# Three heads' diagonal blocks solved in the attention's slots in place of the keys' stage

### What is the reference?

```python
q = l2norm(q) * DK ** (-0.5)
k = l2norm(k)
...
def step(S, inp):
    qt, kt, vt, gt, bt = inp
    S = S * jnp.exp(gt)[..., None, None]
    pred = jnp.einsum('bhk,bhkv->bhv', kt, S)
    u = (vt - pred) * bt[..., None]
    S = S + jnp.einsum('bhk,bhv->bhkv', kt, u)
    o = jnp.einsum('bhk,bhkv->bhv', S, qt)
    return (S, o)
_, oT = jax.lax.scan(step, S0, (qT, kT, vT, gT, bT))
```

### What does the change do?

Heads 13, 14 and 15 leave the keys' stage after the fifth preparing instruction: their decayed blocks are stored in a new DRAM tensor, and nothing of them is inverted or turned there. In the attention a head at a time is loaded again. In slots 1, 19 and 37 VectorE makes the start of the inverse, in 15 slots from 2, 20 and 38 on it does two of the 30 steps in each, between the gate and `den`; in slots 17, 35 and 53 ScalarE turns the result. The two forms are stored in slots 17 and 18, 35 and 36, 53 and 54; head 13's are first loaded in slot 51. Room in SBUF comes from `ap`, whose masked products keep 64 columns where they had 128.

```diff
+LATE = ((13, 1), (14, 1), (15, 1))
+LATE_PAIRS = QUAD - 2
...
+    SOLVED = len(GROUPED) - 2
+    LATE_PREP = 5
...
+    prep_of = lambda k: PREP * min(k, SOLVED) + LATE_PREP * max(0, k - SOLVED)
...
+                def store_prepared(k):
+                    h, n = first_of[k], GROUPED[k]
+                    sp.wait_ge(prep, prep_of(k + 1))
+                    heads = K[:, ring_of(h):ring_of(h) + n, :, :].rearrange("p h j i -> p h (j i)")
+                    sp.dma_start(m.late_dram[L][h - LATE[0][0]:h - LATE[0][0] + n].rearrange("h p n -> p h n"),
+                                 heads).then_inc(late_out, 16)
...
-                    if k + 1 == len(GROUPED) or behind[k + 1] + 7 > SLOTS:
+                    if k >= SOLVED:
+                        store_prepared(k)
+                    elif behind[k + 1] + 7 > SLOTS:
                         store_blocks(k)
+                sp.wait_ge(late_out, 16 * (len(GROUPED) - SOLVED))
                 for par in range(2):
-                    groups = len(range(par, len(GROUPED), 2))
+                    groups = len(range(par, SOLVED, 2))
                     sp.wait_ge(k_out[par], 16 * SLOTS // 2)
                     sp.wait_ge(t_out[par], 16 * groups)
-                sp.wait_ge(tt_out, 16 * len(GROUPED))
+                sp.wait_ge(tt_out, 16 * SOLVED)
...
-                transpose_blocks(len(GROUPED) - 2)
-                transpose_blocks(len(GROUPED) - 1)
...
+                        dve.wait_ge(solve, STEPS * min(k, SOLVED))
...
+                    if k >= SOLVED:
+                        dve.wait_ge(prep, prep_of(k + 1))
+                        continue
...
-        ap = sb("ap", [P, 2, GROUPS, BATCH, 2, P])
+        ap = sb("ap", [P, 2, GROUPS, BATCH, HALF + P])
...
+        LATE_INIT, LATE_SOLVE, LATE_TURN = (1, 19, 37), ((2, 2), (20, 2), (38, 2)), ((17,), (35,), (53,))
...
+                def load_prepared(k):
+                    n = LATE[k][1]
+                    sp.dma_start(late_k[:, 0:n, :, :].rearrange("p h j i -> p h (j i)"),
+                                 m.late_dram[L][k:k + 1].rearrange("h p n -> p h n")).then_inc(late_in, 16)
+
+                def store_solved(k):
+                    h, n = LATE[k]
+                    sp.wait_ge(late_solve, 2 * LATE_PAIRS * (k + 1))
+                    sp.dma_start(m.t_dram[L][h:h + n].rearrange("h p i c -> p h (i c)"),
+                                 late_t[:, 0:n, :, :].rearrange("p h i c -> p h (i c)")).then_inc(late_t_out, 16)
+
+                def store_turned(h):
+                    sp.wait_ge(late_turned, h - LATE[0][0] + 1)
+                    sp.dma_start(m.tt_dram[L][h].rearrange("q p i c -> (q p) (i c)"),
+                                 late_tt[QUAD:, :, :].rearrange("p i c -> p (i c)")).then_inc(late_tt_out, 16)
+
+                def late_transfers(it):
+                    for k, (h, n) in enumerate(LATE):
+                        if it == LATE_TURN[k][0]:
+                            store_solved(k)
+                        for j in range(n):
+                            if it == LATE_TURN[k][j] + 1:
+                                store_turned(h + j)
+                        if k > 0 and it == LATE_INIT[k] - 2:
+                            load_prepared(k)
+
+                load_prepared(0)
...
+                        for k, (lh, n) in enumerate(LATE):
+                            if following(h, c) == (lh, 0):
+                                sp.wait_ge(late_t_out, 16 * (k + 1))
+                                sp.wait_ge(late_tt_out, 16 * (lh + n - LATE[0][0]))
                         load_blocks(*following(h, c))
+                    late_transfers(4 * h + c)
...
+                def turn_late(k, j):
+                    done = LATE[k][0] + j - LATE[0][0]
+                    act.wait_ge(late_solve, 2 * LATE_PAIRS * (k + 1))
+                    if done > 0:
+                        act.wait_ge(late_tt_out, 16 * done)
+                    nc.scalar.activation(late_tt[:, :, :], late_t[:, j, :, :].rearrange("p i c -> p c i"),
+                                         ACT.Copy).then_inc(late_turned, 1)
...
+                    for k, (lh, n) in enumerate(LATE):
+                        for j in range(n):
+                            if it == LATE_TURN[k][j]:
+                                turn_late(k, j)
...
+                def late_work(it):
+                    for k, (h, n) in enumerate(LATE):
+                        begin, pairs = LATE_SOLVE[k]
+                        if it == LATE_INIT[k]:
+                            prepare_late(k, n)
+                        for j in range(1, LATE_PAIRS + 1):
+                            if it == begin + (j - 1) // pairs:
+                                solve_late(k, n, j)
+
+                def prepare_late(k, n):
+                    dve.wait_ge(late_in, 16 * (k + 1))
+                    if k > 0:
+                        dve.wait_ge(late_t_out, 16 * k)
+                        dve.wait_ge(late_turned, LATE[k][0] - LATE[0][0])
+                    nc.vector.tensor_scalar(late_t[:, 0:n, :, :], late_k[:, 0:n, :, :].rearrange("p h j i -> p h i j"),
+                                            -1.0, None, ALU.mult).then_inc(late_init, 1)
+                    dve.wait_ge(late_init, 2 * k + 1)
+                    ones = late_t[:, 0:n, :, :].rearrange("p h i j -> p h (i j)")[:, :, 0:QUAD * QUAD:QUAD + 1]
+                    nc.vector.memset(ones, 1.0).then_inc(late_init, 1)
+
+                def solve_late(k, n, j):
+                    done = 2 * (LATE_PAIRS * k + j - 1)
+                    Kk, t = late_k[:, 0:n, :, :], late_t[:, 0:n, :, :]
+                    below = QUAD - 1 - j
+                    prod = late_step[:, 0:n, 0:below * j].rearrange("p h (i c) -> p h i c", c=j)
+                    if j == 1:
+                        dve.wait_ge(late_init, 2 * (k + 1))
+                    if done > 0:
+                        dve.wait_ge(late_solve, done)
+                    nc.vector.tensor_tensor(prod, bcast(Kk[:, :, j, j + 1:], 3, j), bcast(t[:, :, j, 0:j], 2, below),
+                                            ALU.mult).then_inc(late_solve, 1)
+                    dve.wait_ge(late_solve, done + 1)
+                    nc.vector.tensor_tensor(t[:, :, j + 1:, 0:j], t[:, :, j + 1:, 0:j], prod,
+                                            ALU.subtract).then_inc(late_solve, 1)
...
+                    late_work(it)
                     for g in range(GROUPS):
```

More of the change, by code:

```diff
@@ L329, in key_blocks @@
             "gains_ok", "lane_cleared", "prep", "solve", "tt_ok", "minus_ok"))
-        k_out, t_out, tt_out = by_parity("k_out"), by_parity("t_out"), sem("tt_out")
+        k_out, t_out, tt_out, late_out = by_parity("k_out"), by_parity("t_out"), sem("tt_out"), sem("late_out")
         kk_out = [sem(f"kk_out_{i}") for i in range(RINGK)]
@@ L595, in _ @@
                     nc.vector.tensor_scalar(n2[:, 0:size, :], diagonal(Kk), NORM_EPS, None, ALU.add).then_inc(prep, 1)
-                    dve.wait_ge(prep, PREP * k + 1)
+                    dve.wait_ge(prep, prep_of(k) + 1)
                     nc.vector.reciprocal(rn2[:, 0:size, :], n2[:, 0:size, :]).then_inc(prep, 1)
-                    dve.wait_ge(prep, PREP * k + 2)
+                    dve.wait_ge(prep, prep_of(k) + 2)
                     nc.vector.tensor_tensor(diagonal(diag[:, 0:size, :, :]), rn2[:, 0:size, :], beta[:, heads, :],
                                             ALU.mult).then_inc(prep, 1)
-                    dve.wait_ge(prep, PREP * k + 3)
+                    dve.wait_ge(prep, prep_of(k) + 3)
                     dve.wait_ge(gains_ok, last_of[k] + 1)
                     if k >= 1:
-                        dve.wait_ge(solve, STEPS * k)
+                        dve.wait_ge(solve, STEPS * min(k, SOLVED))
                     every = lambda t: t.rearrange("p h i j -> p (h i j)")
@@ L607, in _ @@
                                                  every(diag[:, 0:size, :, :]), 0.0, ALU.mult, ALU.add).then_inc(prep, 1)
-                    dve.wait_ge(prep, PREP * k + 4)
+                    dve.wait_ge(prep, prep_of(k) + 4)
                     nc.vector.tensor_tensor(Kk, Kk, decay[:, 0:size, :, :], ALU.mult).then_inc(prep, 1)
+                    if k >= SOLVED:
+                        dve.wait_ge(prep, prep_of(k + 1))
+                        continue
                     dve.wait_ge(prep, PREP * k + 5)
@@ L693, in delta_attention @@
         ss_o = sb("ss_o", [P, GROUPS, BATCH])
+        late_k = sb("late_k", [P, 1, QUAD, QUAD])
+        late_t = sb("late_t", [P, 1, QUAD, QUAD])
+        late_tt = sb("late_tt", [P, QUAD, QUAD])
+        late_step = sb("late_step", [P, 1, (QUAD // 2) * (QUAD // 2 - 1)])
         den = sb("den", [P, GROUPS, BATCH])
@@ L728, in delta_attention @@
         qd_ok, fac_ok = pair("qd_ok"), pair("fac_ok")
+        late_in, late_init, late_solve, late_turned, late_t_out, late_tt_out = (sem(x) for x in (
```

(12 more changed lines are left out.)

### Where does the old version spend its time?

How to read it: one execution, slowest core, us unless ns; L and a number is a source line. 1 busy time by engine, 2 the same in 40 slices (tenths; PEclk the granted TensorE clock), 3 DMA queues, 4 the chain that set the end, 5 groups by cost and what they waited for, 6 DMA issues and landing times. The chain is left out here.

```text
span 4773.0 us, 93590 instructions
## 1 busy us (share of the span) xinstructions
PE 4393.9 (92%) x32596; PEld 3619.4 (76%) x32596; DVE 3868.8 (81%) x8126; ACT 3005.2 (63%) x9834; POOL 1009.3 (21%) x1252
## 2 busy tenths in 40 slices
PE   5899948999999999999959999299999999999998
PEld 3578736888888888888845877288888888888887
DVE  5938987888888888888851599788888888888887
ACT  1146636777777777777721666267777776767675
POOL 0014421122221212212100344021212122221211
PEclk8999978999999999999979999599999999999999
DMA  1035642232222223223210556222322222322222
GB/s 57 16 96 172 185 129 87 83 85 77 83 80 83 80 78 83 78 82 89 65 31 7 148 176 194 88 80 81 86 77 80 77 83 77 83 79 83 73 83 66
DMA packets 580414, 422.57 MB, mean 89 GB/s; under 512 B 392808, under 2 KB 476312, under 8 KB 579502
## 3 DMA queue, kind: packets, MB, share of 16 engines
q1 hardware_dynamic: 563566, 408.20, 29.4%
q0 software_dynamic: 16384, 8.42, 1.0%
HBM read 296.24 MB, written 120.16 MB: 87 GB/s over the span
## 5 line engine op out<-in xcount | busy, mean ns | idle before, releaser
L1232 DVE SCALAR_TENSOR_TENSOR conv_l<-mix_l,taps_l,conv_l 128x512 f32<-128x512 f32 x1152 | 869.1, 764 | 62.7 <-ACT conv_l L1051 21.9
L854 PE MATMUL pj_l<-x_high,w_high_l 128*128 128x512 f32 x1280 | 574.5, 449 | 160.5 <-ACT w_high_l L1060 160.5
L1435 POOL TENSOR_TENSOR fac_l<-den_l,powers 128x4 f32<-128x4 f32 x256 | 258.5, 1012 | 1622.5 <-DVE den_l L1356 1621.1
L1198 ACT ACTIVATE Z_l<-gb_l 128x128 f32<-128x128 f32 x1024 | 266.6, 288 | 433.1 <-PE gb_l L1014 433.0
L854 PE MATMUL pj_l<-x_high,w_low_l 128*128 128x512 f32 x1280 | 519.7, 406 | 2.6
L854 PE MATMUL pj_l<-x_low,w_high_l 128*128 128x512 f32 x1280 | 514.0, 402 | 0.0
L637 POOL DMA_DIRECT2D own_dram<-key_kkS_l x512 | 296.0, 585 | 925.5 <-ACT key_kkS_l L509 915.2
L1023 PE MATMUL gb_l<-wo_l,gT_l 128*128 128x256 f32 x2048 | 480.0, 384 | 0.0
L1023 PEld LDWEIGHTS gb_l<-wo_l,gT_l 128*128 128x128 f32 x2048 | 372.6, 190 | 69.7 <-ACT Z_l L1198 25.6
L1366 DVE SCALAR_TENSOR_TENSOR x<-gb_l,fac_l,x 128x256 f32<-128x256 f32 x1024 | 412.9, 476 | 13.6 <-POOL fac_l L1435 4.0
L854 PEld LDWEIGHTS pj_l<-x_high,w_high_l 128*128 128x128 f32 x1280 | 243.2, 190 | 219.0 <-ACT w_high_l L1060 160.8
(11 more groups left out here) (204 smaller groups left out, 10588.5 us busy)
## 6 DMA issues: line engine op xcount, KB each, us to landing
rows_l<-rows_dram SPq DMA_DIRECT2D x128, 1024.0 KB, 5.6
k_dram<-kT_l SPq DMA_DIRECT2D x128, 256.0 KB, 2.3
kk_dram<-key_kkS_l SPq DMA_DIRECT2D x128, 256.0 KB, 2.4
kq_l<-k_dram SPq DMA_DIRECT2D x128, 256.0 KB, 3.3
kkS_l<-kk_dram SPq DMA_DIRECT2D x128, 256.0 KB, 5.9
w_raw_l<-in_wx SPq DMA_DIRECT2D x32, 640.0 KB
lane_k_l<-own_dram SPq DMA_DIRECT2D x32, 512.0 KB, 4.1
t_dram<-lane_t_l SPq DMA_DIRECT2D x14, 1024.0 KB, 4.9
```

The lines of the kernel that those rows point to most:

```text
L854: ins = nc.tensor.matmul(pj_bank(c, t), wt[:, k, t, :], xt[:, k, :, at], start=(k == 0 and n == 0), stop=(k == KD - 1 and n == 2))
L1198: ins = nc.scalar.activation(Z[:, g, bank(b)], gb[:, 0, g, bank(b)], ACT.Square, accum_out=ss_o[:, g, b:b + 1])
L1232: ins = nc.vector.scalar_tensor_tensor(out, mix[:, t, :, i:i + P], wt(i), out, ALU.mult, ALU.add)
L1435: nc.gpsimd.tensor_tensor(fac[:, g, :], den[:, g, :], m.powers[:, 1, :], ALU.pow).then_inc(fac_ok[g], 1)
```

### How long did it take before?

| | |
|---|---|
| Time, median of 3 | 4766.57 us |
| Profiled execution: its own time, its span | 4774.79 us, 4773.0 us |
| Busy over the span: PE, PEld, DVE | 4393.9 (92%), 3619.4 (76%), 3868.8 us (81%) |
| Busy over the span: ACT, POOL | 3005.2 (63%), 1009.3 us (21%) |
| Load of one head's blocks into lanes (32 issues), issue to landing | 4.1 us |
| Window 680 to 690 us: PE, DVE, ACT busy | 0.00, 9.38, 3.82 us; granted TensorE clock 0.50 |
| Window 1300 to 1900 us: PE, DVE, ACT busy | 596.53, 523.70, 458.63 us; granted TensorE clock 1.00 |

### What was expected?

VectorE alone was taken to bound each keys' stage end, and the attention to pay for steps its first wait could not hold. 4766.6 - 108 + 27 gave about 4685 us, range 4666 to 4712 us.

### What happened to the run time?

Faster: a run takes 1.7% less time than it did.

The kernel after takes 4686.28 us (median of 4 runs, 4685.42 to 4688.77) against 4768.05 us for the kernel before (4 runs, 4763.95 to 4771.02): a ratio of 0.9828, with a 95% interval of 0.9816 to 0.984, or some 82 us less. The profiled executions took 4685.42 and 4774.79 us, with spans of 4683.6 and 4773.0 us, 89.4 us apart.

The account below looks back on a forecast made before the run.

Parts of the forecast that it names:

- The end of the keys' stage: End of each keys' stage, TensorE idle and VectorE alone setting the time: 54 us saved a layer, 108 in the two.
- The 4.1 us from the request to the lanes: Keys' stage end after the change: head 15's lanes land 4.1 us after their request, at about 657 us.
- the 4.4 for preparing the last head: Keys' stage end: head 15's five preparing instructions take 4.4 us once its lanes have landed.
- the 4.1 for storing and closing: Keys' stage end: 4.1 us for store and closing, from 6.1 us less about 2 us of ScalarE's turn.
- The price in the attention: Attention: 90 slots each pay 0.28 us of steps not fitting the first den's wait, 25 us; with starts and turns, 27.
- The length of the steps: One head's 30 steps took 21.5 us; two cost 1.43 us on average, about 1.2 at the ends, 1.75 in the middle.
- The second wait can't absorb it: Attention slots: VectorE's 0.87 us wait before the second den hides no steps, since fac from the first den opens x's additions.
- Starts and turns, 2 or 3 us: Attention: the three starts and turns in each layer add 2 or 3 us more.
- The way to a slower kernel: Attention slots bound by VectorE throughout: 90 slots cost 129 us, kernel about 4790 us; chance of slower by over 0.2%: 0.04.

### Why was the prediction right, and where it was not?

**The end of the keys' stage: right.** The main cause of the faster kernel is that VectorE's inversion of three heads' blocks no longer stands, with TensorE idle, at the end of each keys' stage. The prediction took the last keys' work for a stretch with TensorE idle and VectorE alone on the path, and put the saving at 54 us a layer. From the request of the last head's lanes to the next stage's first load it was 66.61 and 66.22 us and is 13.48 and 13.55: 53.1 and 52.7 us less, 105.8 in all of the 108 forecast. With the last head alone moved the stretch took 44.06 and 43.31 us and the kernel 4734.52; with all three moved and none of their steps computed at all, the kernel took 4666.56. That last time is 103 us under the 4769.64 us of the kernel before; by the traces the ends of the two stages give 105.6 us of it (66.61 - 13.68 and 66.22 - 13.55), less 1.7 for the one turn told below. The 4.1 us from the request to the lanes, the 4.4 for preparing the last head and the 4.1 for storing and closing came out as 4.3 (650.24 to 654.58), 4.4 (654.58 to 658.99) and 4.7 (658.99 to 663.72). "Perfetto Trace Analysis" in the Trainium skill, section Optimization Strategies, says that when the matmul engine idles for others, the engines on the critical path are the ones to work on; this trace agrees, with TensorE at 0.00 us of work and VectorE at 9.38 in the 10 us from 680 before the change.

**The price in the attention: the size near, its spread wrong.** The prediction allowed 27 us and the attentions grew by 16.9 and 4.2 us, 21.1 together. But it reached its 25 us for the steps as 90 slots with the same excess of 0.28 us, from the wait of 1.12 us in one slot that works on a second chunk. That step failed: the wait before the first `den`, VectorE's first small instruction that needs ScalarE's squares, depends on the chunk. It was about 1.5 us in first chunks, 1.1 in second, 1.6 in fourth, so a slot's two steps, 1.4 us on average and 1.7 at most, cost about nothing in the first and fourth and 0.4 us at most in the second. In third chunks VectorE is late already: it waited 0.00 us there in layer 0, and up to 1.6 us of the steps' 1.7 went straight into a slot's length; the slots grew by 15.4 us in layer 0. With the steps left out of the third chunks' slots alone (12 of 45) the kernel took 4669.49 us, close to the 4666.56 with no steps at all; with the steps in those slots alone it took 4687.22, as much as with all. The total nearly holds because an excess too large for the first and fourth chunks' 23 slots in a layer (about none was paid there) met one too small for the third chunks' 12 (1.3 us a slot in layer 0, 0.5 in layer 1). That these come so near to one another is luck, and so is part of the closeness of the whole: the stage ends gave 2 us less than forecast and the attention took 6 us less, which pull opposite ways, and the kernel came out at 4686.28 us where 4685 was forecast.

The length of the steps was also read a little wrong, at 21.5 us for one head's 30 from 691.70 us. That is the start of the second step; the first begins at 691.23:

```profile
691.23 0.19 DVE L623 TENSOR_TENSOR lane_decay_l<-lane_k_l,lane_t_l 128x30 f32<-128x30 f32 x1
691.45 0.21 DVE L626 TENSOR_TENSOR lane_t_l<-lane_t_l,lane_decay_l 128x30 f32<-128x30 f32 x1
691.70 0.22 DVE L623 TENSOR_TENSOR lane_decay_l<-lane_k_l,lane_t_l 128x58 f32<-128x58 f32 x1
```

So the 30 took 21.9 us and two of them 1.46, and a slot's two steps at either end of a head take 0.9 us and not the 1.2 forecast. That adds 0.03 us a slot, under 3 us in all; and 1.43 less 1.12 is 0.31 us and not 0.28, which is 28 us for 90 slots and not 25.

**The second wait can't absorb it: right in layer 0, wrong in layer 1's third chunks.** The prediction said that the wait before the second `den` doesn't help, since GpSimd's `fac`, which opens the additions into `x`, hangs on the first. In layer 0 that holds: in slot 9, a second chunk's, the second wait shrank from 0.87 to 0.44 us and the slot still grew by 0.43; in slot 10, a third chunk's, a new wait of 1.06 us for `fac` stands before the additions, and the slot grew by 1.59 us for 1.7 us of work. In first and fourth chunks the steps left the second wait at 0.84 us or more, so it was not tested there. Layer 1 makes each gate right behind its half of the state (3370.97 to 3374.31 us before the change), and in its third chunks the second `den` came 1.63 us after the first (0.88 in layer 0's slot) and opened the additions itself; that the order of the gates is the reason was read from the code and the trace and not tried. There the same steps cost 0.79 us, and the third chunks' slots 5.8 us in all where layer 0 paid 15.4.

**Starts and turns, 2 or 3 us: nearly.** They cost 1.6 us, all in one place: in slot 35 of layer 0 ScalarE's turn of 1.96 us stands right in front of the squares, and VectorE's wait for them grew from 1.61 to 3.33 us. With no steps computed that slot was still 1.7 us longer. The other five turns, and the six starts, fell into waits.

**The way to a slower kernel** that the prediction named, nothing of the 1.43 us a slot hidden, was far off. The moved work spans about 128 us for the steps (six heads at 21.3 us in the trace after) and 7 for the starts (six at 1.2). VectorE's waits for the squares fell by 115 us, from 256.8 to 141.4, while its waits for `fac` rose by 20, from 4.0 to 23.8; the attentions grew by 21. These don't add up exactly, since each slot's first step and first `den` start about 0.1 us before the instruction ahead of them ends (984.52 against 983.33 + 1.28).

### What carries over to other kernels?

At the end of a stage where one engine works alone, what is taken off it shortens the kernel until another wait shows: here 6.46 us for the lanes. The same instruction costs nothing where that engine waits in the next stage, so long as nothing needs its result sooner. Before placing it, read the wait for each kind of slot, not one slot or the mean: here the same work, up to 1.7 us, was free in two chunks of four and cost up to 1.6 us in another. And follow which of two waits opens what comes next: in layer 1, where it was the second, half of that work was hidden (0.8 us paid for 1.7).

### What was not expected of the hardware?

The steps are short dependent instructions, and much of each is the same at any size: in the attention 30 elements took 0.19 us on average and 240 took 0.41, so by an estimate from these two some 0.16 us of each are fixed. "VectorE: DVE Perf Modes" in the Trainium skill, section "The TRN2 errata — SBUF-src ops pay a fixed extra latency per instruction", gives (N+151)/0.96 ns for an fp32 addition of two tensors, checked there at 512 and 2048 elements. Carried over to these multiplies and subtracts it makes, as an estimate, 407 ns for 240 elements and 189 for 30, and this trace agrees with 0.40 to 0.41 and 0.18 to 0.21 us. A head alone therefore costs VectorE more than one of a pair. The profile page's groups of the two step instructions, before:

```profile
L626 DVE TENSOR_TENSOR lane_t_l<-lane_t_l,lane_decay_l 128x336 f32<-128x336 f32 (+16 forms) x540 | 252.2, 467 | 18.6
...
L623 DVE TENSOR_TENSOR lane_decay_l<-lane_k_l,lane_t_l 128x336 f32<-128x336 f32 (+16 forms) x540 | 251.3, 465 | 18.6
```

and the groups by line after, in both stages:

```profile
L642 DVE TENSOR_TENSOR lane_t_l<-lane_t_l,lane_decay_l 128x300 f32<-128x300 f32 (+19 forms) x420 | 201.8, 481 | 14.5
L639 DVE TENSOR_TENSOR lane_decay_l<-lane_k_l,lane_t_l 128x300 f32<-128x300 f32 (+19 forms) x420 | 201.1, 479 | 14.5
...
L1403 DVE TENSOR_TENSOR late_t_l<-late_t_l,late_step_l 128x30 f32<-128x30 f32 (+9 forms) x180 | 59.8, 332 | 6.2
L1400 DVE TENSOR_TENSOR late_step_l<-late_k_l,late_t_l 128x30 f32<-128x30 f32 (+9 forms) x180 | 58.7, 326 | 3.1
```

That is 503.5 us of steps before and 521.4 after, 17.9 more for the 120 instructions that parting the pair adds. How much of this was paid was not measured apart from the rest.

The slots repeat closely: with no steps computed, 62 slots of a layer came out within 0.3 us in sum of the kernel before, apart from the slot with the turn, so that effects of 0.2 us a slot can be read from one profile where the whole time scatters by 7 us. The last slot of a layer is the exception: against the kernel before it came out between 1.2 us shorter and 1.2 us longer in the profiles.
